# Two-layer cross-attention and mixture of experts: the turned outputs become an item of their own between the score runs

## The diff under test

The turned outputs become an item of their own in the row of runs: the step hands out 27 items over its 52 slots instead of 26 runs, and the seventh item is `turn_out`. It goes into the slot that the next run would have taken; that run takes the other slot, whose run must have been read (`run_free` one higher), and only the run after it waits for `att_ready`. From there on the slots are swapped. VectorE's clearing of `o_ps` moves from the start to behind the maxima of unit 0.

```diff
-                turn = run[TURN_SLOT][:, 0, :]
...
+                def out_at(u):
+                    return (u + 1) * MAXES + LEAD + NORM_AT
+                def slot_run(g):
+                    return run[(g + sum(1 for u in range(1, NU - 1) if out_at(u) <= g)) % NRS]
+                def out_run(u):
+                    return run[(out_at(u) + u - 1) % NRS if u < NU - 1 else TURN_SLOT][:, 0, :]
...
                         def max_run(v, r, n):
                             batch, i = divmod(n, SLOTS_OF)
-                            pe.wait_ge(run_free, v * MAXES + n + 1)
+                            g = v * MAXES + n
+                            to = slot_run(g)
+                            out_before = [u for u in range(1, NU - 1) if out_at(u) in (g, g - 1)]
+                            pe.wait_ge(run_free, g + 2 if out_before and out_at(out_before[0]) == g else g + 1)
+                            if out_before and out_at(out_before[0]) == g - 1:
+                                pe.wait_ge(att_ready, out_before[0])
...
-                            done = 0
+                            done, items = 0, 0
+                            total = runs + 1 if behind else runs
+                            spread_over = max(runs, MAXES) + 1 if behind else max(runs, MAXES)
...
-                                    while done < min(runs, (n + 1) * max(runs, MAXES) // SLOTS + 1):
+                                    while runs and items < min(total, (n + 1) * spread_over // SLOTS + 1):
+                                        items += 1
+                                        if items == NORM_AT + 1 and behind:
+                                            turn_out(u - 1, out_run(u), out_at(u) + 1)
+                                            continue
                                         at = done_before + done
                                         if at == MAXES:
                                             pe.wait_ge(loaded[(r + 2) % RING], later)
-                                        if done == NORM_AT and behind:
-                                            pe.wait_ge(att_ready, u)
                                         max_run(u + 1 + at // MAXES, (r + 1 + at // MAXES) % RING, at % MAXES)
                                         done += 1
-                                        if done == NORM_AT and behind:
-                                            turn_out(u - 1, (u + 1) * MAXES + LEAD + NORM_AT + 1)
...
-                        nc.vector.memset(o_ps[:], 0.0).then_inc(o_free, 1)
...
                         for n in range(MAXES):
                             maximum(0, 0, n)
+                        nc.vector.memset(o_ps[:], 0.0).then_inc(o_free, 1)
```

More of the change, by code:

```diff
@@ L690, in attend @@
                 TURN_AT = 10
-                assert (LEAD + NORM_AT) % NRS == TURN_SLOT and MAXES % NRS == 0
                 TURN = TURN_AT * G
+                def out_at(u):
[4 more added lines that the diff above has]
+                    return run[(out_at(u) + u - 1) % NRS if u < NU - 1 else TURN_SLOT][:, 0, :]
                 def score_bank(u, n, ahead):
@@ L789, in max_run @@
                             batch, i = divmod(n, SLOTS_OF)
-                            pe.wait_ge(run_free, v * MAXES + n + 1)
+                            g = v * MAXES + n
[4 more added lines that the diff above has]
+                                pe.wait_ge(att_ready, out_before[0])
                             if i < BATCH * NRUN:
                                 q, a = divmod(i, NRUN)
-                                last = duo(run[n % NRS], 0, r, batch * BATCH + q, a * BANK, BANK)
+                                last = duo(to, 0, r, batch * BATCH + q, a * BANK, BANK)
                             else:
                                 for q in range(BATCH):
-                                    last = duo(run[n % NRS], q * REST, r, batch * BATCH + q, NKEY - REST, REST)
+                                    last = duo(to, q * REST, r, batch * BATCH + q, NKEY - REST, REST)
                             last.then_inc(run_ready, 1)
@@ L805, in turn_max, with turn_out @@
                             last.then_inc(rows_turned, 1)
-                        def turn_out(u, runs):
+                        def turn_out(u, turn, runs):
                             pe.wait_ge(o_free, u + 2)
@@ L876, in step @@
                                     if not runs and n == 2 * NORM_AT:
-                                        turn_out(u - 1, NU * MAXES + NRS)
+                                        turn_out(u - 1, out_run(u), NU * MAXES + NRS)
                         pe.sem_inc(pv_done, 3)
@@ L898, in _ @@
                         pe.wait_ge(att_ready, NU - 1)
-                        turn_out(NU - 1, NU * MAXES + NRS)
+                        turn_out(NU - 1, out_run(NU), NU * MAXES + NRS)
                     @block.scalar
@@ L952, in maximum @@
                             dve.wait_ge(run_ready, v * MAXES + n + 1)
+                            made = slot_run(v * MAXES + n)
                             if i < BATCH * NRUN:
                                 at, a = (batch * BATCH + i // NRUN) * DUO, i % NRUN
-                                ins = nc.vector.reduce_max(part_max[r][:, at:at + DUO, a], run[n % NRS][:], AX_X)
+                                ins = nc.vector.reduce_max(part_max[r][:, at:at + DUO, a], made[:], AX_X)
                             else:
@@ L958, in maximum @@
                                 dst = part_max[r][:, at:at + BATCH * DUO, NRUN].rearrange("p (q x) -> p q x", x=DUO)
-                                ins = nc.vector.reduce_max(dst, run[n % NRS][:, :, 0:BATCH * REST].rearrange(
+                                ins = nc.vector.reduce_max(dst, made[:, :, 0:BATCH * REST].rearrange(
                                     "p x (q n) -> p q x n", q=BATCH), AX_X)
@@ L969, in normalize @@
                             dve.wait_ge(o_turned, u + 1)
-                            sums = turn.rearrange("p (t j d) -> p t j d", t=TT, j=G)
+                            sums = out_run(u + 1).rearrange("p (t j d) -> p t j d", t=TT, j=G)
                             step = Steps(dve, nstep, u * NSTEPS)
```

## The computation

```python
x = x + _L0_xattn_ref(_layernorm(x), ctx_1024, ctx_1024, Wq, Wo)
x = x + _L0_ffn_ref(_layernorm(x), ...)
x = x + _L1_xattn_ref(_layernorm(x), ctx_1024, ctx_1024, Wq, bq, ...)
x = x + _L1_ffn_ref(_layernorm(x), ...)
# inside both _xattn_ref, for each batch b and head h:
scores = einsum('bhqd,bhkd->bhqk', Q, K) / sqrt(16)     # 512 x 1601
attn = softmax(scores, axis=-1)
out = einsum('bhqk,bhkd->bhqd', attn, V)                # 512 x 16
```

## Where the time went without the edit

| | |
|---|---|
| median of 3 runs | 2174.97 us (2165.87 to 2181.44) |
| the profiled execution | 2167.28 us, span 2165.5 us, granted clock 0.949 |
| PE busy | 1963.4 us (91%) |
| DVE busy | 1476.9 us (68%) |
| ACT busy | 1195.7 us (55%) |
| exponentials (L927, ACT) | 1664 of mean 601 ns |
| maxima of full runs (L955, DVE) | 768 of mean 1221 ns |
| score matmuls (L852, PE) | 1664 of mean 453 ns |
| run matmuls (L783, PE) | 2048 of mean 416 ns |
| weighing (L827, PE) | 3328 of mean 603 ns |

### One profiled run, no edit

The page is one execution under the profiler, slowest core; times in us unless marked ns, Lnnn a source line. Parts: engine busy times, 40 slices in busy tenths (PEclk is TensorE's granted clock), DMA queues, the critical chain, the costliest instruction groups (busy, mean ns, idle before and its releaser), DMA issues. The chain is left out here.

```text
span 2165.5 us, 31711 instructions
## 1 busy us (share of the span) xinstructions
PE 1963.4 (91%) x11732; PEld 1135.6 (52%) x11732; DVE 1476.9 (68%) x2071; ACT 1195.7 (55%) x2299; POOL 272.1 (13%) x298
## 2 busy tenths in 40 slices
PE   6878999999999968879778799999999998699999
PEld 5753333333333356668667433333333334588888
DVE  4677888888888154456456888888888861754444
ACT  3315777777777722244323077777777775333332
POOL 1020000000000003612361200000000000033222
PEclk9877999999999978989889699999999999899999
DMA  5684564453533041153366743535353503000001
GB/s 206 252 218 66 71 151 66 60 68 57 72 53 45 23 127 32 59 194 94 102 248 222 182 64 57 71 55 73 53 75 50 83 4 74 15 15 30 19 12 39
DMA packets 109082, 187.08 MB, mean 86 GB/s; under 512 B 30018, under 2 KB 75754, under 8 KB 108804
## 3 DMA queue, kind: packets, MB, share of 16 engines
q1 hardware_dynamic: 103668, 168.15, 36.6%
q0 software_dynamic: 5264, 16.91, 2.3%
HBM read 114.41 MB, written 70.07 MB: 85 GB/s over the span
## 5 line engine op out<-in xcount | busy, mean ns | idle before, releaser
L927 ACT ACTIVATE a_prob<-a_score 128x512 f32<-128x512 f32 (+1 forms) x1664 | 870.4, 601 | 249.8 <-PE a_score L852 249.3
L955 DVE TENSOR_REDUCE a_part_max<-a_run 128x2 f32<-128x1024 f32 x768 | 906.8, 1221 | 146.8 <-PE a_run L783 146.7
L852 PE MATMUL a_score<-a_qst,a_kst 50*128 50x512 f32 (+1 forms) x1664 | 611.7, 453 | 7.4 <-ACT a_prob L927 3.4
L852 PEld LDWEIGHTS a_score<-a_qst,a_kst 50*128 50x128 f32 (+1 forms) x1664 | 269.3, 183 | 512.5 <-ACT a_prob L927 482.0
L783 PE MATMUL a_run<-a_kst,a_qst 48*128 48x512 f32 (+1 forms) x2048 | 508.3, 416 | 30.4 <-DVE a_part_max L955 22.1
L827 PE MATMUL a_o_ps<-a_prob,a_va 128*17 128x512 f32 (+1 forms) x3328 | 441.8, 603 | 3.0 <-ACT a_prob L927 0.9
L783 PEld LDWEIGHTS a_run<-a_kst,a_qst 48*128 48x128 f32 x2048 | 245.3, 194 | 105.7 <-DVE a_part_max L955 68.3
L720 POOL TENSOR_TENSOR a_max_cols<-a_neg_max,a_zero 128x16 fp32r<-128x16 f32 x32 | 7.1, 222 | 1073.8 <-DVE a_neg_max L965 1073.8
L1847 DVE TENSOR_TENSOR golden_hidden<-golden_sg,golden_ups 128x512 f32<-128x512 f32 x64 | 43.9, 688 | 125.9 <-PE golden_ups L146 84.7
L1798 ACT ACTIVATE golden_sg<-golden_gps 128x512 f32<-128x512 f32 x64 | 38.3, 598 | 147.7 <-PE golden_gps L146 147.6
L827 PEld LDWEIGHTS a_o_ps<-a_prob,a_va 128*17 128x17 f32 (+1 forms) x3328 | 56.0, 95 | 107.9 <-ACT a_prob L927 57.1
(11 more groups left out here) (251 smaller groups left out, 1957.8 us busy)
## 6 DMA issues: line engine op xcount, KB each, us to landing
a_kst<-kparts SPq DMA_DIRECT2D x192, 200.1 KB, 7.2
kparts<-p_parts SPq DMA_DIRECT2D x32, 800.5 KB, 8.9
vals<-p_vst SPq DMA_DIRECT2D x8, 1768.0 KB, 6.0
a_va<-vals SPq DMA_DIRECT2D x32, 442.0 KB, 11.1
a_qst<-qparts SPq DMA_DIRECT2D x192, 64.0 KB, 7.7
cx<-in_ctx SPq DMA_DIRECT2D x6, 1536.0 KB
qparts<-p_parts SPq DMA_DIRECT2D x32, 256.0 KB, 5.6
sorted_in<-so_nothing POOLq DMA_DIRECT2D x1, 5120.0 KB, 18.1
```

What stands on the lines that cost most here:

```text
L852: nc.tensor.matmul(bank[0:kn, :], kst[r][at, j // DUO, k0:k0 + kn], qst[r][at, j // DUO, :], start=True, stop=True).then_inc(s_ready, 1)
L927: nc.scalar.activation(prob[(t % 2 if t < KT - 1 else 2) * G + j][0:kn, :], score_bank(u, t * G + j, ahead)[0:kn, :], ACT.Exp, scale=SCALE ...
L955: ins = nc.vector.reduce_max(part_max[r][:, at:at + DUO, a], run[n % NRS][:], AX_X)
```

## Expected

The loop from weighing to weighing was taken to bound the attention steps. 1.4 + 0.94 - 0.8 = 1.5 us a step, about 40 us over 26 full steps, gave 2175 + 40 = 2215 us, range 2196 to 2230 us.

## Measured

Slower: a run takes 2.8% more time than it did.

The changed kernel takes 2232.58 us (median; 2226.49 to 2245.61) against 2176.92 us for the kernel before in the same rounds: the ratio of the runs is 1.0276 (95% interval 1.0232 to 1.032), that of the two medians 1.0256. That is slower, as forecast, but by 56 us where 40 us were forecast, and above the range of 2196 to 2230 us. The profiled execution took 2226.49 us, the shortest of the four; its span is 2224.7 us, its mean granted clock 0.936 (before 0.949; 0.924 to 0.933 in the other three).

What follows compares the result with a forecast made beforehand.

Steps and rivals of the forecast that it cites:

- The places of the runs: Attention steps: 27 items over 52 slots drift from odd to even slots, put at 1.4 + 0.94 us a step.
- a run behind 26, 30, ..., 46: Late loops of a step: a run between weighing and score of `j == 3` costs 0.23 us, six 1.4 us.
- three runs in the loop over the step's end: Runs behind slots 50, 0 and 1 share one loop, more than VectorE takes: 0.94 us more a step.
- 0.8 us of the turn's loop is won: Loop around the turn, 3.74 us against 2.54 undisturbed: its waits go, its transposes stay, 0.8 us won each step.
- The step that failed: Last sum: 1.4 + 0.94 - 0.8 = 1.5 us a step, for 26 full steps about 40 us.
- the step with 18 runs: Step 14, late in which no run is made between the scores: claimed about even.
- the moved clearing of the outputs' bank: VectorE's clearing of `o_ps`, moved behind the maxima of unit 0: claimed to cost or win nothing.
- The strongest way to the other side: Moved runs hide beside score matmuls, step 0's end being warm-up; only the turn's 0.8 us counts: 2154 us; no own chance.

## Review

### Why the prediction had the direction right and the size too small

The kernel got slower by 2.76% (1.0232 to 1.032), 56 us between the medians, for two reasons, and the prediction had only the first. In the words used here, TensorE goes in each step through 52 slots, one score matmul each; a loop reaches from one weighing of the values to the next, four slots on; a run is a product made between the scores, whose row maxima VectorE takes.

**The places of the runs: about 39 us, as predicted.** Handing out 27 items over 52 slots moves the runs behind slots 26, 28, ..., 50. The prediction said that a run behind 26, 30, ..., 46 falls between the weighing and the next score, inside the loop that TensorE and ScalarE go round, for 0.23 us each and 1.4 us a step. Measured: 0.22 to 0.24 us in four of the six, 0.44 us in the one with the eight short products, none in the loop that turns the maxima; 1.4 us together. That the sum comes out is luck in this one point: one loop cost nothing, another twice as much. It said that three runs in the loop over the step's end cost 0.94 us; measured 0.93 us. It said that 0.8 us of the turn's loop is won; measured 0.83 us (3.73 to 2.60 us in its old loop, 2.60 to 2.90 us in its new one). Sum: 35.67 to 37.16 us a step, 1.49 us, times 26. With seven score matmuls of a step made twice into the same bank, in time in which TensorE waits, and nothing moved, none of the 28 steps began at the lower clock, the full ones still took 37.15 us each, and the kernel took 2206.85 us against 2168.34 us for the kernel before: 38.5 us. With the same 27 items put back behind odd slots and the last one moved into the loop that turns the maxima, a step takes 35.14 us, and the kernel is faster than before: 2152.96 us, 0.9909 times (0.9872 to 0.9945). Of the two costs 0.29 us a step are left there, in that loop. So the swapped slot and the turn as an own item are a gain; their places in the row are the loss.

**The step that failed: the sum went from 1.5 us a step straight to about 40 us for 26 full steps.** It took every step at the clock of the rows that it was read from. A term was missing, the clock that falls behind the new wait: 22 us by the ratios (2.76% less the 1.76% that is left with the repeated scores), 17 us by the medians. Over the step's end TensorE now waits 0.62 us for VectorE, and behind that wait the granted clock fell to its lower level, 0.50, in six of 28 steps of the profiled execution. In four of the six the three loops that follow take about 4.27, 5.18 and 3.50 us where they take 2.60, 2.90 and 2.59, and the step 42.0 instead of 37.16 us; the six cost 26 us together. The mean granted clock fell from 0.949 to 0.936. In the trace of the kernel before a sign of it could be read: of its 28 steps the one that began at the lower level stood behind a wait of 1.14 us for a DMA.

Which wait does it was tried both ways. Two scores a step computed twice in the loop over the step's end cut the wait there to 0.38 us and give 2207.97 us, with two shorter falls. Five scores a step computed twice in the late loops, where TensorE waits 0.22 us for ScalarE, leave the wait at the step's end at 0.62 us and give 2244.91 us with 12 falls. This holds beyond the profiled executions: the granted clock was 0.946 to 0.950 in the four runs with the former, 0.921 to 0.931 in the four with the latter, and 0.924 to 0.936 in the four of the changed kernel. With the items behind odd slots the late loops have no such wait at all, the step's end keeps its own, and the kernel took 2260.16 us with falls in 26 of 28 steps; the same two scores computed twice brought it to 2170.53 us with five shorter falls. So most falls follow the wait at the step's end. The Trainium skill, "TensorE: Matmul & The Clock Gate", tells in the section "A second HAM failure mode: psum-queue depth-cycling" of a kernel in which short idle times of TensorE between groups of matmuls came often enough that its clock swung between the two levels; the trace here agrees in that the clock fell behind a wait of 0.62 us, and here there is one such wait in a step of 37 us.

Two points stay open. The wait stands in every full step of the changed kernel, yet the clock fell in six; with the items behind odd slots a wait of the same length (0.60 to 0.62 us) was followed by a fall in nearly every step. The two profiles exaggerate this, as the former is the shortest of its kernel's four runs and the latter the longest of five. The four long falls of the changed kernel begin the same steps, 5 and 10, in both layers, so the moment at which a wait comes may matter beside its length; no run tried that. And one fall of the 2152.96 us kernel had no wait ahead of it that the profile shows.

**Smaller points.** The prediction called the step with 18 runs about even: 35.47 to 35.53 us, so it is. It called the moved clearing of the outputs' bank nothing: that wasn't tried alone, and the steps account for the time without it. The strongest way to the other side, that the moved runs hide beside score matmuls, didn't happen: all but the one in the loop that turns the maxima cost 0.22 us or more. The range ended 2.6 us too low, since it had room for an error in the terms, not for a term that wasn't there.

### What to carry to other kernels

When an item is added to a row that is spread by a formula, write out the new places of all the others: here one item more put six of them inside the loop that sets the time and a third run into a loop that has time for two, which turned a gain of 0.9% into a loss of 2.8%. A rhythm that leaves a new wait on TensorE can have a second price, the clock behind it: look at the duration of one fixed matmul after each such wait, and hold the range open for it. Filling part of the wait with a score matmul made twice is both a test and a remedy: two a step took the kernel with its items behind odd slots from 2260 to 2171 us, as long as the kernel before. Taking the wait away, by moving one run to a loop with time for it, gave more: 2153 us.

### What the hardware showed that was not expected

A wait of about 0.6 us, in a stretch where TensorE is otherwise kept at work, was followed in four steps of the changed kernel by three loops that ran at the lower clock or partly so, 4.9 us lost; the loop with the wait is itself only 0.93 us longer. And the number of such falls doesn't follow from the number of waits: of two kernels with a wait of 0.60 to 0.63 us in each full step, one had 26 steps with a fall in its profiled execution and the other six. More matmuls in other loops didn't help: with five more a step, away from that wait, there were 12 falls in the profiled execution and the median was 2244.91 us, against six and 2232.58 us without them. Whether that is more isn't shown, as the intervals of the two ratios overlap (1.0283 to 1.0373 and 1.0232 to 1.032).
